# Slot attention with slots on the partitions: 32-column blocks for scores and values, totals as a value column, squares on ScalarE

### What does this kernel compute?

```python
Pn = rmsnorm(P, input_norm_w)
k_proj = Pn @ Wk.T
v_proj = Pn @ Wv.T
for _ in range(3):
    sn = rmsnorm(slots, slot_norm_w)
    q_proj = sn @ Wq.T
    scores = jnp.einsum('bkd,bmd->bkm', q_proj, k_proj) * SCALE
    attn = jax.nn.softmax(scores, axis=-2)                            # over the slots
    attn = attn / (jnp.sum(attn, axis=-1, keepdims=True) + EPS)       # over the keys
    updates = jnp.einsum('bkm,bmd->bkd', attn, v_proj)
    slots = gru_cell(updates, slots, gru_wih, gru_whh, gru_bih, gru_bhh)
x = x + slots
```

### Which lines change?

The scores now have the slots on the partitions: the queries of one batch are a stationary block of 32 columns, and its 257 context columns move; the four batches write the four quarters of the partitions. The result is scaled by the slots' norm on its way out of PSUM and turned back by three transposes, so that the softmax is done as before with the keys on the partitions; the last key of the four batches goes through a block of its own (`logit_last`). The value product has the slots on the partitions too (32-column blocks of the shares, 257 moving columns). The 257th column of the value rows is the root of the mean square, so the product's last column is the total of the shares. The quotient is taken on the way out of PSUM, and the updates are turned by two transposes. The padded weight tiles, the products for totals and slot norms, and the wide multiplication of the weights on GpSimd go. The context's mean squares move from VectorE (batch statistics) to ScalarE (squares with an accumulated sum, nine per group of a pair). Each engine's program is now a list of half rounds, in which the next half round's queries, scores and softmax run among this one's updates and gates.

```diff
+                    nc.gpsimd.tensor_scalar(eps_sq[par][:, :], total_sq[par][:, :], D * 1e-6, None, ALU.add
+                                            ).then_inc(sqe_ready[par], 1)
+                    pool.wait_ge(sqe_ready[par], n + 1)
...
+                    nc.gpsimd.tensor_scalar(mse[par][:, 0:FULL], ms[par][:, 0:FULL], 1e-6, None, ALU.add
+                                            ).then_inc(mse_ready[par], 1)
+                    nc.gpsimd.tensor_scalar(mse[par][:, FULL:], ms[par][:, FULL:].broadcast_to([P, TB]), 1e-6, None, ALU.add
+                                            ).then_inc(mse_ready[par], 1)
+                    pool.wait_ge(mse_ready[par], 2 * pair + 2)
                     own_wait(pool, k)
-                    nc.gpsimd.tensor_tensor(own_weights(par), e[par][:, :, :].rearrange("p (b t) s -> p b t s", t=3),
-                                            invr[par][:, :].rearrange("p (b t) -> p b t", t=3).unsqueeze(3)
-                                            .broadcast_to([P, TB, 3, S]), ALU.mult).then_inc(weight_ready[par], 1)
+                    nc.gpsimd.tensor_tensor(rms[par][:, :], mse[par][:, :], k.const("minus_half")[:, 0:3 * TB], ALU.pow
+                                            ).then_inc(pow_ready[par], 1)
+                    pool.wait_ge(pow_ready[par], pair + 1)
+                    own_wait(pool, k)
+                    nc.gpsimd.tensor_tensor(valid_rms[par][:, :], rms[par][:, :], k.const("last_key"), ALU.mult
+                                            ).then_inc(rms_ready[par], 1)
+                    nc.gpsimd.tensor_tensor(rows[par][:, :, D], rms[par][:, 0:FULL + 1], mse[par][:, 0:FULL + 1], ALU.mult
+                                            ).then_inc(root_ready[par], 1)
...
-                    nc.tensor.matmul(bank(par, BA)[:, 2 * P:3 * P], k.const("ones"), srs_diag[par][:, :],
-                                     start=True, stop=True).then_inc(srs_done[par], 1)
...
                 def scores(pair, n, par):
                     pe.wait_ge(ctxT_loaded[par], 16 * C * (pair + 1))
+                    own_wait(pe, k)
                     pe.wait_ge(q_ready[par], C * n + C)
-
-
-                    for b in range(TB):
-                        for t in range(KT2):
-                            for c in range(C):
-                                nc.tensor.matmul(bank(par, BA)[:, (b * 3 + t) * S:(b * 3 + t) * S + P],
-                                                 ctxT[par][:, c, b, t * P:(t + 1) * P],
-                                                 qT[par][:, c, b * S:b * S + P], start=c == 0, stop=c == C - 1)
-                    lastcol = bank(par, BA)[:, 0:TB * 3 * S].rearrange("p (b t s) -> p b t s", b=TB, t=3)[:, :, 2, :]
                     for c in range(C):
-                        last = nc.tensor.matmul(lastcol, lastT[:, c, :], qT[par][:, c, 0:P].rearrange("p (b s) -> p b s", b=TB),
-                                                start=c == 0, stop=c == C - 1)
+                        for b in range(TB):
+                            last = nc.tensor.matmul(logit_bank(par)[b * S:(b + 1) * S, :], qT[par][:, c, b * S:(b + 1) * S],
+                                                    ctxT[par][:, c, b, :], start=c == 0, stop=c == C - 1)
                     last.then_inc(scores_done[par], 1)
 
+                def turn_back(n, par):
+
+                    pe.wait_ge(last_ready[par], n + 1)
+                    for t in range(KT2):
+                        nc.tensor.transpose(back_bank(par)[:, t * P:(t + 1) * P], logit[par][:, t * P:(t + 1) * P], k.ident)
+                    nc.tensor.transpose(back_bank(par)[:, KT2 * P:(KT2 + 1) * P], logit_last[par][:, :], k.ident
+                                        ).then_inc(back_done[par], 1)
+
+                def updates(pair, n, par):
+
+                    pe.wait_ge(root_ready[par], pair + 1)
+                    own_wait(pe, k)
+                    pe.wait_ge(weight_ready[par], n + 1)
+                    nc.tensor.matmul(u_bank(par), weight[par][:, FULL:, :].rearrange("p b s -> p (b s)"), rows[par][:, FULL, :],
+                                     start=True, stop=False, skip_group_check=True)
+                    for t in range(KT2):
+                        for b in range(TB):
+                            last = nc.tensor.matmul(u_bank(par)[b * S:(b + 1) * S, :], weight[par][:, t * TB + b, :],
+                                                    rows[par][:, t * TB + b, :], start=False, stop=t == KT2 - 1,
+                                                    skip_group_check=True)
+                    last.then_inc(u_done[par], 1)
+
+                def turn_updates(n, par):
+
+                    pe.wait_ge(u_ready[par], n + 1)
+                    for c in range(C):
+                        last = nc.tensor.transpose(turn_bank(par)[:, c * P:(c + 1) * P], u[par][:, c * P:(c + 1) * P], k.ident)
+                    last.then_inc(ut_done[par], 1)
+
...
-                def updates(pair, n, par):
-
-                    pe.wait_ge(rows_loaded[par], 16 * TB * (pair + 1))
-                    pe.wait_ge(share_ready[par], n + 1)
-                    pe.wait_ge(weight_ready[par], n + 1)
-                    shares = share[par][:, :, :].rearrange("p (b t) s -> p b t s", t=3)
...
+                def step(item):
+                    pair, r, n, par = item
+                    ahead = following(*item)
+                    updates(pair, n, par)
+                    if ahead:
+                        turn(*ahead)
+                    hidden_n(par)
+                    if ahead:
+                        queries(*ahead[2:])
+                    turn_updates(n, par)
+                    if ahead:
+                        scores(ahead[0], *ahead[2:])
+                    gates_rz(n, par, 0)
+                    if ahead:
+                        turn_back(*ahead[2:])
+                    gates_rz(n, par, 1)
+                    gates_n(n, par)
+                    if ahead:
+                        hidden_rz(ahead[3])
+                each_item(pe, step)
...
+                def context_squares(pair, par, blocks):
+                    act.wait_ge(rows_loaded[par], 16 * PER_ROWS * (pair + 1))
+                    own_wait(act, k)
+                    for i in blocks:
+                        if i >= 2:
+                            act.wait_ge(ms_ready[par], (FULL + 1) * pair + i - 1)
+                            own_wait(act, k)
+                        nc.scalar.activation(squares[par][:, i % 2, :], rows[par][:, i, 0:D], ACT.Square, scale=float(D) ** -0.5,
+                                             accum_out=ms[par][:, i:i + 1]).then_inc(ms_ready[par], 1)
+
...
+                def queries_out(n, par):
+                    act.wait_ge(q_done[par], n + 1)
+                    nc.scalar.activation(qT[par][:, 0, :], query_bank(par, 0), ACT.Copy, scale=w_in[:, 0:1]
+                                         ).then_inc(q_ready[par], 1)
+
+                def logits_out(n, par):
+                    act.wait_ge(srs_ready[par], n + 1)
+                    own_wait(act, k)
+                    act.wait_ge(scores_done[par], n + 1)
+                    nc.scalar.activation(logit[par][:, :], logit_bank(par), ACT.Copy, scale=srs[par][:, 0:1]
+                                         ).then_inc(logit_ready[par], 1)
 
...
+                def updates_out(n, par):
+                    act.wait_ge(colinv_ready[par], n + 1)
+                    nc.scalar.activation(u[par][:, :], u_bank(par)[:, 0:D], ACT.Copy, scale=colinv[par][:, 0:1]
+                                         ).then_inc(u_ready[par], 1)
+
+                def updates_turned(n, par):
+                    act.wait_ge(ut_done[par], n + 1)
+                    nc.scalar.copy(uT[par][:, :, :].rearrange("p c n -> p (c n)"), turn_bank(par)).then_inc(ut_ready[par], 1)
+
...
+                def step(item):
+                    pair, r, n, par = item
+                    ahead = following(*item)
+                    if ahead:
+                        if ahead[1] == 0:
+                            context_squares(ahead[0], ahead[3], range(0, 5))
+                        turned(*ahead[2:])
+                    updates_out(n, par)
+                    if ahead:
+                        square(*ahead[1:])
+                        queries_out(*ahead[2:])
+                    updates_turned(n, par)
+                    if ahead:
+                        if ahead[1] == 0:
+                            context_squares(ahead[0], ahead[3], range(5, FULL + 1))
+                        logits_out(*ahead[2:])
+                    gate_tanh(n, par)
+                    if ahead:
+                        exponentials(*ahead[2:])
+                    candidate(n, par)
+                each_item(act, step)
...
+                def totals_out(n, par):
+                    dve.wait_ge(u_done[par], n + 1)
```

(179 more changed lines are left out.)

286 lines of the change are left out of this document (71 added, 215 removed).

### Where does the old version spend its time?

How to read it: one execution, slowest core, us unless ns; L and a number is a source line. 1 busy time by engine, 2 the same in 40 slices (tenths; PEclk the granted TensorE clock), 3 DMA queues, 4 the chain that set the end, 5 groups by cost and what they waited for, 6 DMA issues and landing times. The chain is left out here.

```text
span 1582.1 us, 28194 instructions
## 1 busy us (share of the span) xinstructions
PE 1369.8 (87%) x8800; PEld 1150.4 (73%) x8801; DVE 755.6 (48%) x2135; ACT 472.5 (30%) x1293; POOL 409.2 (26%) x501
## 2 busy tenths in 40 slices
PE   6999999787687999638999999999689859999994
PEld 4777777557666999527777777778459749989893
DVE  3555555539843000265465564565537433434333
ACT  2555555223213444200011110101124114444441
POOL 3111111135321222152011021121038213333331
PEclk9999999788888999859999999999889859999997
DMA  6111111060016666427020110200000046876874
GB/s 208 48 43 50 50 50 40 2 212 1 0 34 187 202 195 205 137 92 230 28 81 0 54 53 0 80 28 1 1 0 1 27 137 209 252 231 239 247 223 150
DMA packets 105349, 159.20 MB, mean 101 GB/s; under 512 B 20648, under 2 KB 81994, under 8 KB 105296
## 3 DMA queue, kind: packets, MB, share of 16 engines
q1 hardware_dynamic: 100880, 146.46, 29.8%
q0 software_dynamic: 4416, 12.06, 2.2%
HBM read 149.28 MB, written 9.18 MB: 100 GB/s over the span
## 5 line engine op out<-in xcount | busy, mean ns | idle before, releaser
L1850 PEld LDWEIGHTS ps<-e_xT,e_win 128*128 128x128 f32 x2208 | 257.0, 195 | 20.3 <-issue 18.9
L1850 PE MATMUL ps<-e_xT,e_win 128*128 128x128 f32 x2208 | 260.7, 279 | 11.3 <-DMA e_bin<-in_L_ffn_bg_dram 6.8
L1861 PE MATMUL ps<-w_second,e_hT 128*128 x736 | 166.5, 379 | 0.0
L1861 PEld LDWEIGHTS ps<-w_second,e_hT 128*128 128x128 f32 x736 | 136.3, 190 | 16.6
L2035 DVE SCALAR_TENSOR_TENSOR e_hT<-e_tanh,e_gelu 128x128 f32<-128x128 f32 x184 | 58.8, 319 | 163.8 <-ACT e_tanh L1894 162.0
L1891 ACT ACTIVATE e_gelu<-ps,e_bin 128x128 f32<-128x128 f32 x184 | 67.6, 368 | 139.1 <-PE ps L1850 130.5
L1275 PEld LDWEIGHTS ps<-sa_qT,sa_ctxT 128*128 128x128 f32 x768 | 91.3, 197 | 11.9 <-DVE sa_qT L1435 6.7
L1275 PE MATMUL ps<-sa_qT,sa_ctxT 128*128 128x128 f32 x768 | 93.5, 282 | 6.7 <-DVE sa_qT L1435 4.0
L1312 PE MATMUL ps<-sa_weight,sa_rows 128*128 128x128 f32 x768 | 96.6, 280 | 0.0
L1897 ACT ACTIVATE e_hT<-ps,e_bin 128x128 f32<-128x128 f32 x184 | 67.6, 368 | 91.1 <-PE ps L1850 78.7
L1312 PEld LDWEIGHTS ps<-sa_weight,sa_rows 128*128 128x128 f32 x768 | 92.7, 197 | 0.0
(11 more groups left out here) (293 smaller groups left out, 2567.3 us busy)
## 6 DMA issues: line engine op xcount, KB each, us to landing
e_win<-in_L_ffn_W_dram SPq DMA_DIRECT2D x23, 1024.0 KB
e_win<-in_L_ffn_Wi_dram SPq DMA_DIRECT2D x23, 1024.0 KB, 8.6
e_win<-in_L_ffn_Wg_dram SPq DMA_DIRECT2D x23, 1024.0 KB, 9.5
ca_ctxT<-in_ctxT_dram SPq DMA_DIRECT2D x32, 257.0 KB, 2.9
sa_ctxT<-in_ctxT_dram SPq DMA_DIRECT2D x16, 514.0 KB, 4.3
w_second<-in_L_ffn_W_dram SPq DMA_DIRECT2D x8, 1024.0 KB, 12.3
sa_rows<-in_ctx_dram SPq DMA_DIRECT2D x32, 256.0 KB, 3.7
w_second<-in_L_ffn_Wo_dram SPq DMA_DIRECT2D x8, 1024.0 KB, 11.9
```

The costliest lines, as they stand in the source:

```text
L1850: last = nc.tensor.matmul(ps[:, HB + n % 4, i * SLOT:(i + 1) * SLOT], w[:, par, c, n * P:(n + 1) * P], xT[:, c, :], start=c == 0, stop=c = ...
L1861: last = nc.tensor.matmul(ps[:, YB, 0:D], hT[:, par, n, :], k.w_second[:, one, n, :].rearrange("p e d -> p (e d)"), start=n == 0, stop=n = ...
```

### How long did it take before?

| | |
|---|---|
| time, median of 3 runs | 1583.37 us (1582.35 to 1586.62) |
| profiled execution: its own time, its span | 1583.89 us, 1582.1 us |
| busy share of the span: TensorE, VectorE, ScalarE, GpSimd | 87%, 48%, 30%, 26% |
| slot attention, 840 to 940 us of the span: TensorE busy | 95.40 us of 100 |
| the same stretch: VectorE, ScalarE, GpSimd busy | 56.21, 10.28, 15.58 us |
| granted TensorE clock in that stretch | 1.00 of full speed |

### What was expected?

TensorE bounded the half rounds before; afterwards a chain of about 13.3 us, 14 in the mean with the squares' delay. 24 x (17.6 - 14.1) = 84 us saved gives 1500 us, 1455 to 1550 in 8 of 10 cases.

### What happened to the run time?

New time over old: 0.9225, so faster.

The changed kernel takes 1462.4 us (median of 4 runs, 1460.9 to 1464.8) beside 1585.0 us for the kernel before: a ratio of 0.9225, 95% interval 0.921 to 0.924. The forecast was 1500 us, 1455 to 1550; the direction holds and the time lies inside, but the saving is 122.6 us where 84 were worked out.

A forecast was written before the change was run, and what follows sets the result against it.

The forecast's parts named there:

- TensorE set the pace before: In the half rounds before the change, TensorE is 95% busy, with about 16.7 us of work in each 17.6 us.
- the chain from one value product to the next: After the change, this sequence in a half round decides, at about 13.3 us; TensorE has some 13 us of work.
- ten terms: Steps of a half round from value product to shares, such as values 2.5, queries 1.7, scores 2.4 us; text's sum 13.3.
- scores 2.1 us, values 2.5: New 32-column products per half round: scores 16 x 0.13 us, values 2 x 0.23 + 2.1 us; before, 4.0 and 4.7.
- the factor 0.57: 64-wide column blocks took 1.02 us for 16 passes against 1.79 at full width; the same was assumed for 32-wide blocks.
- The squares' delay of 1 to 2 us in every third half round: ScalarE's context squares and the GpSimd power behind them delay every third half round by that, giving 14 us in the mean.
- The way to the other side: 32-column blocks run one after another: scores 3.7, values 4.1 us, half round 18 us, kernel 1593 us; slower given 0.11.
- ScalarE's added steps: In the case of blocks one after another, these help bring the half round to 18 us; not priced separately.

### Why was the prediction right, and what it mis-sized?

**Main cause.** Of the 122.6 us that the change saves, 102 come from the 32-column blocks of scores and values, which run at the same time on TensorE, four side by side. With the same passes at 128 columns and all else unchanged (the kernel then leaves the separation of the four batches out), the kernel took 1564.3 us, 102 us more than the changed kernel's 1462.4; each of the two products grew from 1.0 to 3.5 us, and the half round (24 of them make the stage) from 11.5 to 16.5 us. The starts show the blocks side by side: four passes start within 0.02 us of each other and the next four 0.22 to 0.24 us later, which is the distance at which full-width passes start one by one. The Trainium skill, "TensorEngine Tiling (Array Packing)", section Theoretical Speedup, gives up to 4 times for a dimension of at most 32. The runs agree, with 3.5 times.

**TensorE set the pace before: right.** It was busy 95.4 of 100 us in this stage, a half round took 17.5 us in the mean, and TensorE waited for the shares (the softmax's result, which the value product takes) ahead of only two of the 24 value products.

**Afterwards the chain from one value product to the next sets the pace: right.** The forecast added ten terms up: value product, slots turned, what shows of the hidden product, queries, scores, scaled copy, turning back, centring, exponential, shares. They make the chain in the trace, and eight of them came within 0.3 us. With 1.72 us of TensorE's work per half round taken out (the product of slots and hidden weights for two gates), the half round stayed at 11.50 us where the clock stayed full (in four of 23 steps), and TensorE waited 2.17 us for the shares in place of 0.26. A TensorE that is 93% busy was not what set the end.

**The step that was mis-sized: scores 2.1 us, values 2.5.** The forecast took the factor 0.57 that 64-wide blocks had shown against full width and applied it to 32-wide blocks. But 0.57 is what two blocks side by side give, and 32 columns let four in, so the factor should have been half of it. Measured at 257 moving columns, 16 passes add 3.5 us at 128 columns, 1.89 at 64 and 1.0 at 32. The two terms were too long by 2.1 us together (values 1.63 in all, the scores with their tail 1.15 where 2.4 was put). That is all of the distance between the forecast chain of 13.5 and the measured 11.5; the other eight terms come to 0.1 us more than was put. It is also why 1462.4 lies near the low end of the stated range. With 64-column blocks, for which the factor does hold, the kernel took 1495.2 us, within 5 us of the forecast of 1500.

**A sum that was written down wrong.** The forecast's text gives 13.3 us for the ten terms; they make 13.5. With 1 to 2 us in every third half round that is 14.0, close to the 14.1 with which the text then works out its 84 us, so the forecast hardly moves.

**The squares' delay of 1 to 2 us in every third half round: right.** Those half rounds are 13.2 to 13.4 us, 1.7 above the others, and VectorE waits 1.2 to 1.3 us in each of the seven for GpSimd's power, as the forecast had it. The squares themselves were not priced as a gain; put back on VectorE as batch statistics they made the kernel 1480.7 us, 18 us slower, and TensorE's granted clock then fell in five of these seven half rounds (0.81 to 0.90), so a part of the 18 us may be the clock's; no run divides it.

**The way to the other side.** Blocks one after another were put at 1593 us. With full-width blocks, which do run one after another, the kernel took 1564.3 us in the one run taken, 22 us less than before: the half round was 16.5 us and not 18. The two products cost what was forecast (3.6 and 4.0 us where 3.7 and 4.1 were put), and the ten terms with them make 16.7; the further 1.3 us that the forecast allowed for ScalarE's added steps did not show, and all half rounds had the same length, those with the squares too. Those last 22 us against the kernel before come from what else changed (no products for totals and slot norms, fewer moving columns, the new order, the squares). Of these only the squares were taken alone, and not at full width, so this remainder stays undivided.

### What carries over to other kernels?

When the stationary operand is narrow, count how many blocks of it fit side by side in 128 columns and divide the full-width time by that number (here two gave 1.9 times, four 3.5); do not carry the factor of one width over to another. Then add up the chain that is left, because the engine that was the limit may keep a high busy share and no longer set the pace. Before you take work off TensorE that lies in such a wait, look at the granted clock: the work may be what keeps it up.

### What did the runs show of the hardware that was not expected?

- Taking work away cost time. Without 1.72 us of TensorE's work in each half round, the granted clock fell from 1.00 to between 0.74 and 0.83 in three successive windows of 40 us, that is, TensorE changed between 2.4 and 1.2 GHz, and the kernel went from 1462.4 to 1517.5 us. Ahead of one such fall TensorE had stood still for 2.17 us, and 16 passes then took 1.94 us in place of 1.07. The Trainium skill, "TensorE: Matmul & The Clock Gate", section Part 1: The HAM clock gate, calls the low clock the default and says that activity releases it. The trace agrees in so far as less work went with the low clock.
- The order of passes on column blocks hardly matters: with four passes of one block in a row in the program a product added 1.03 us, with the four blocks in turn 1.00 to 1.01. In both, the passes start in groups of four.
- The change between full-width and 32-column passes is cheap: two full-width passes ahead of the 32-column ones added 0.63 us, ahead of other full-width ones 0.54; and from the last 32-column pass of the values to the next product it was 0.31 us, from the last full-width one 0.22. The Trainium skill, "TensorEngine Tiling (Array Packing)", section Key Properties, says that changing the tiling mode drains TensorE. Here a change costs 0.09 us more each way; that the drain is the reason is not shown.
